# Routing a second expert layer by groups of two token tiles inside the stage before it

## What was changed

Routing of the second layer is cut into `choose`, `place` and `plan`. The first two run for one group of two tiles and stand in VectorE's order between the mixing of later groups. The table is now laid out as position by expert (8 columns, 1,152 rows), so a slot does not depend on the counts of all tiles; a pair is written as soon as its group is placed. GpSimd issues the scatters of groups 0 and 1 during mixing and of groups 2 and 3 behind it. After the plan, SyncE loads the rows of each tile as a column of its own (expert and chunk from the plan), six in front and the others by pairs during the expert stage. The up products of the shared expert's first half move between the groups on TensorE, its down products for the second half behind the experts; the first half's result is added by VectorE in place of GpSimd.

```diff
@@ -48,8 +48,9 @@
         self.extra = (TOK * top - experts) // P if own_tiles else 0
 
         self.tiles = self.main + self.last_round
-        self.cols = 64 if own_tiles else self.tiles
-        self.entries = TOK * self.cols if own_tiles else P * self.cols
+        self.cols = 64 if own_tiles else experts
+        self.width = 64 if own_tiles else self.tiles
+        self.entries = (TOK if own_tiles else TOK + P) * self.cols
...
+                def column(t, e, j, signal):
+                    sp.dma_start(table[y.n][:, t, :], tab_dram[y.n].rearrange("(j p c) w -> j p c w", p=P, c=y.cols)
+                                 [bass.ds(j, 1), :, bass.ds(e, 1), :].rearrange("j p c w -> p (j c) w")).then_inc(f[signal], 16)
+
+                def chunks(p):
+                    return [sp.value_load(chunk[0:1, bass.ds(p * 2 + h, 1)], min_val=0, max_val=NT) for h in range(2)]
+
                 def owners(p):
                     return [sp.value_load(owner[0:1, bass.ds(p * 2 + h, 1)], min_val=0, max_val=y.E - 1) for h in range(2)]
...
@@ -395,9 +406,15 @@
 
                     sp.wait_ge(job_full, done_count("x", B - 1))
                 else:
+                    for q in range(B):
+                        sp.wait_ge(f["x_ready"], q + 1)
+                        store_rows(y, q * QT, (q + 1) * QT)
                     sp.wait_ge(f["plan_ready"], 1)
+                early = []
                 for p in range(PAIRS):
                     own = None if y.own else owners(p)
+                    if not y.own:
+                        early.append((own, chunks(p)))
                     load_w(w13, wi, p, p, "ld_w13_", own)
                     load_w(w2, wo, p, p, "ld_w2_", own)
                 if y.own:
@@ -406,13 +423,17 @@
                         store_rows(y, b * QT, (b + 1) * QT)
                     sp.wait_ge(x3_ready, 1)
                     store_rows(y, NT - QT, NT)
+                sp.wait_ge(f["scattered"], 16 * NT * y.K)
+                if y.own:
+                    sp.dma_start(table[y.n][:].rearrange("p c w -> p (c w)"),
+                                 tab_dram[y.n][0:P * y.cols, :].rearrange("(p c) w -> p (c w)", p=P)).then_inc(f["tab_ld"], 16)
                 else:
-                    for q in range(B):
-                        sp.wait_ge(f["x_ready"], q + 1)
-                        store_rows(y, q * QT, (q + 1) * QT)
-                sp.wait_ge(f["scattered"], 16 * NT * y.K)
-                sp.dma_start(table[y.n][:].rearrange("p c w -> p (c w)"),
-                             tab_dram[y.n][0:P * y.cols, :].rearrange("(p c) w -> p (c w)", p=P)).then_inc(f["tab_ld"], 16)
+                    for t in range(2 * PAIRS):
+                        column(t, early[t // 2][0][t % 2], early[t // 2][1][t % 2], "tab_ld" if t < PAIRS else "tab_b")
+                    for p in range(PAIRS, 2 * PAIRS):
+                        own, part_of = owners(p), chunks(p)
+                        for h in range(2):
+                            column(2 * p + h, own[h], part_of[h], "tab_c")
 
                 def pair(p, s):
...
+                def columns_of_pair(p):
+
+                    own, part_of = owners(p), chunks(p)
+                    d = p - 2 * PAIRS
+                    if d > 1:
+                        sp.wait_ge(f[f"tab_d{d % 2}"], 32 * (d // 2))
+                    for h in range(2):
+                        column(2 * p + h, own[h], part_of[h], f"tab_d{d % 2}")
+
                 turns = (pairs - PAIRS) // PAIRS
-                with sp.Fori(0, turns) as it:
-                    for u in range(PAIRS):
-                        pair(it * PAIRS + u, u)
-                for p in range(turns * PAIRS, pairs - PAIRS):
+                if y.own:
+                    with sp.Fori(0, turns) as it:
+                        for u in range(PAIRS):
+                            pair(it * PAIRS + u, u)
+                for p in range(turns * PAIRS if y.own else 0, pairs - PAIRS):
                     pair(p, p % PAIRS)
+                    if not y.own:
+                        columns_of_pair(p + 2 * PAIRS)
                 if y.last_round:
                     n = sp.value_load(nextra[0:1, 0:1], min_val=0, max_val=y.tiles)
...
@@ -534,6 +571,11 @@
                 f = fs[y.n]
 
                 def fetch_tile(t):
+                    if not y.own and t in (PAIRS, 2 * PAIRS):
+                        gp.wait_ge(f["tab_b" if t == PAIRS else "tab_c"], 16 * (PAIRS if t == PAIRS else 2 * PAIRS))
+                    if not y.own and t >= 4 * PAIRS and t % 2 == 0:
+                        d = t // 2 - 2 * PAIRS
+                        gp.wait_ge(f[f"tab_d{d % 2}"], 32 * (d // 2 + 1))
...
-                gp.wait_ge(f["sh_free"], HT)
-                step.done(gp.tensor_scalar(sh_y[:], sh_y[:], tg[:, 2 + y.n:3 + y.n], None, ALU.mult))
-                gp.tensor_tensor(x_sb[:, 0:HT, :], x_sb[:, 0:HT, :], sh_y[:], ALU.add).then_inc(f["shared_added"], 1)
+                if y.own:
+                    gp.wait_ge(f["sh_free"], HT)
+                    step.done(gp.tensor_scalar(sh_y[:], sh_y[:], tg[:, 2 + y.n:3 + y.n], None, ALU.mult))
+                    gp.tensor_tensor(x_sb[:, 0:HT, :], x_sb[:, 0:HT, :], sh_y[:], ALU.add).then_inc(f["shared_added"], 1)
                 for t in range(NB, 9):
                     gp.wait_ge(f["xT2_full"], t - NB + 1)
...
@@ -672,16 +715,31 @@
                 step.wait()
                 gp.sem_inc(scaled, 1)
                 root(0, 1)
+                gp.wait_ge(blank, 32)
                 for g in range(B):
+                    ready = []
+                    if g > 1:
+                        ready = [(t, k) for t in range((g - 2) * QT, (g - 1) * QT) for k in range(L1.K)]
                     root(g, 3 * g + 2)
+                    if ready:
+                        gp.wait_ge(fs[1]["slots_ready"], g - 1)
+                        enter(L1, *ready[0])
                     if g + 1 < B:
                         root(g + 1, 3 * g + 3)
+                    if ready:
+                        enter(L1, *ready[1])
                     root(g, min(3 * g + 4, 3 * B))
+                    for t, k in ready[2:]:
+                        enter(L1, t, k)
+                for g in range(B - 2, B):
+                    gp.wait_ge(fs[1]["slots_ready"], g + 1)
+                    for t in range(g * QT, (g + 1) * QT):
+                        for k in range(L1.K):
+                            enter(L1, t, k)
 
             dispatch(L0)
             experts(L0)
             mixing()
-            dispatch(L1)
             experts(L1)
...
+            def choose(g):
+
+                f, E, K = fs[1], L1.E, L1.K
+                lo, hi = g * QT, (g + 1) * QT
+                pr, pk = probs[:, lo:hi, 0:E], picks[:, lo:hi, 0:E]
+                dve.wait_ge(f["r_act"], g + 1)
+                step.done(V.tensor_scalar(pr, pr, 1.0, None, ALU.add))
+                step.done(V.reciprocal(pr, pr))
+                step.done(V.tensor_tensor(pk, pr, bc(scal[:, 5:5 + E], 1, QT), ALU.add))
+                for i in range(lo, hi):
+                    step.add(V.max(top8[:, i, :], picks[:, i, 0:E]))
+                step.wait()
+                for i in range(lo, hi):
+                    step.add(V.max_index(idx8[:, i, :], top8[:, i, :], picks[:, i, 0:E]))
+                step.wait()
+                step.done(V.tensor_copy(idxf[:, lo:hi, :], idx8[:, lo:hi, :]))
+                for k in range(K):
+                    step.add(V.tensor_tensor(hot[:, lo:hi, k, 0:E], bc(iota_e[:, 0:E], 1, QT), bc(idxf[:, lo:hi, k], 2, E), ALU.is_equal))
+                step.wait()
+                V.tensor_tensor(member[:, lo:hi, 0:E], hot[:, lo:hi, 0, 0:E], hot[:, lo:hi, 1, 0:E], ALU.add).then_inc(f["mem_ready"], 1)
+                for k in range(K):
+                    step.add(V.tensor_tensor(hot2[:, lo:hi, k, 0:E], hot[:, lo:hi, k, 0:E], pr, ALU.mult))
+                step.wait()
+                for k in range(K):
+                    step.add(V.tensor_reduce(wts[:, lo:hi, k], hot2[:, lo:hi, k, 0:E], AX.X, ALU.add))
+                step.wait()
+                r = rsm[:, lo:hi]
+                step.done(V.tensor_tensor(r, wts[:, lo:hi, 0], wts[:, lo:hi, 1], ALU.add))
+                step.done(V.tensor_scalar(r, r, 1e-12, None, ALU.max))
+                step.done(V.reciprocal(r, r))
+                step.add(V.scalar_tensor_tensor(out=entry[1][:].bitcast(F32)[:, lo:hi, :, 2], in0=wts[:, lo:hi, 0:K], scalar=tg[:, 3:4],
+                                                in1=bc(r, 2, K), op0=ALU.mult, op1=ALU.mult))
+
+            def place(g):
+
+                f, E, K = fs[1], L1.E, L1.K
+                lo, hi = g * QT, (g + 1) * QT
+                pb = posb[:, lo:hi, 0:E]
+                dve.wait_ge(f["pos_full"], g + 1)
+                step.done(V.scalar_tensor_tensor(out=pb, in0=bank[7][:, lo * E:hi * E].rearrange("p (t e) -> p t e", e=E), scalar=float(L1.cols),
```

(293 more changed lines are left out.)

51 lines of the change are left out of this document (12 added, 39 removed).

## What the kernel has to compute

```python
def _L1_ffn_ref(x, gate_w, router_bias, W1, W3, W2, sw1, sw3, sw2):
    X = x.reshape(-1, D)
    logits = jnp.einsum('td,ed->te', X, gate_w)
    scores = jax.nn.sigmoid(logits)
    sel = scores + router_bias[None, :]
    _, idx = jax.lax.top_k(sel, K)                      # K = 2 of E = 8
    w = jnp.take_along_axis(scores, idx, axis=1)
    w = w / jnp.clip(jnp.sum(w, axis=-1, keepdims=True), 1e-12)
    gate_full = jnp.zeros((T, E)).at[jnp.arange(T)[:, None], idx].set(w)
    h1 = jnp.einsum('td,edh->eth', X, W1)
    h3 = jnp.einsum('td,edh->eth', X, W3)
    y = jnp.einsum('eth,ehd->etd', jax.nn.silu(h1) * h3, W2)
    out = jnp.einsum('etd,te->td', y, gate_full)
    shared = jnp.einsum('th,dh->td', jax.nn.silu(X @ sw1.T) * (X @ sw3.T), sw2)
    return out + shared
...
x = x + jnp.tanh(g_xattn[1]) * _L1_xattn_ref(_layernorm(x), ...)       # mix
x = x + jnp.tanh(g_ffn[1]) * _L1_ffn_ref(_layernorm(x), ...)
```

## Baseline

| what | us |
|---|---|
| median of 3 runs (624.02 to 628.3) | 626.51 |
| the profiled execution's own time | 625.65 |
| its span in the profile | 623.9 |
| TensorE busy in 557 to 606 (49 us, 18 expert tiles) | 47.62 |
| GpSimd's table scatters, both layers (48) | 49.8 |

### Its profile

One profiled execution on the slowest core, in us unless ns is written; L12 is line 12 of the kernel. 1 busy time (PEld: TensorE's weight loads), 2 busy tenths in 40 slices (PEclk: granted clock), 3 DMA queues, 4 the chain that ended last, 5 costly groups with the idle time before them and its releaser, 6 DMA issues.

```text
span 623.9 us, 10751 instructions
## 1 busy us (share of the span) xinstructions
PE 539.0 (86%) x3442; PEld 360.1 (58%) x3442; DVE 343.9 (55%) x1005; ACT 221.1 (35%) x442; POOL 314.9 (50%) x316
## 2 busy tenths in 40 slices
PE   3899999999899698997799999999939558959980
PEld 1566667676666554635577777777724444437750
DVE  6787888889785678411244444444405945123434
ACT  3266766757766132110133333332210232102320
POOL 2230241255325324776877777777741304778750
PEclk9989999999999789999699999999978759979995
DMA  8310110500000080000388888888636000816935
GB/s 294 130 35 3 36 35 2 180 1 3 1 3 1 21 256 1 1 2 11 88 267 266 261 259 261 268 255 260 203 118 249 1 1 7 271 54 207 313 119 203
DMA packets 40752, 77.14 MB, mean 124 GB/s; under 512 B 8802, under 2 KB 16682, under 8 KB 40576
## 3 DMA queue, kind: packets, MB, share of 16 engines
q1 hardware_dynamic: 31680, 63.82, 31.6%
q0 software_dynamic: 9024, 12.72, 6.7%
HBM read 69.79 MB, written 14.57 MB: 135 GB/s over the span
## 4 chain that ended last, share of the span: by engine, by line
PE 66%; POOL 9%; DVE 8%; DMA 8%; issue 5%; ACT 2%; SPq 0%; POOLq 0%; DVEq 0%; ACTq 0%
PE bank L1702 15%; PE bank L1720 10%; PE bank L1521 10%; POOL table L518 8%; PE bank L1507 6%; PE bank L1536 5%; PE bank L1674 4%; PE bank L1422 3%; PE bank L1710 3%; PE bank L1692 3%; PE bank L1430 2%; DMA stage<-rows_x,table_sb 2%; DMA stage<-token_y 2%; DMA token_y<-stage,table_sb 2%; DVE st L1134 1%
## 5 line engine op out<-in xcount | busy, mean ns | idle before, releaser
L1702 PE MATMUL bank<-stage 128*128 128x352 f32 x312 | 110.8, 479 | 0.5
L529 POOL DMA_INDIRECT token_y<-stage,table_sb x78 | 79.4, 1018 | 30.5 <-issue 19.0
L523 POOL DMA_INDIRECT stage<-rows_x,table_sb x78 | 79.9, 1024 | 27.9 <-issue 19.2
L786 DVE CUSTOM_DVE_ANT_0 stage<-bank,stage 128x512 f32<-128x512 f32 x128 | 80.8, 687 | 17.1 <-PE bank L1507 14.5
L1247 ACT ACTIVATE stage<-bank 128x512 f32<-128x512 f32 x128 | 69.7, 599 | 48.4 <-PE bank L1521 48.4
L1720 PE MATMUL bank<-stage,e_hT 88*128 88x256 f32 x312 | 81.4, 383 | 1.0 <-DVE e_hT L1071 1.0
L1521 PEld LDWEIGHTS bank<-ident,stage 128*128 128x128 f32 x512 | 55.5, 141 | 35.5 <-issue 33.0
L1064 DVE TENSOR_TENSOR e_h<-e_act,bank 128x176 f32<-128x176 f32 x78 | 26.3, 338 | 85.8 <-ACT e_act L1329 85.8
L1521 PE MATMUL bank<-ident,stage 128*128 128x128 f32 x512 | 70.4, 280 | 3.1 <-ACT stage L1247 2.7
L1720 PEld LDWEIGHTS bank<-stage,e_hT 88*128 88x128 f32 x312 | 60.0, 193 | 22.7 <-DVE e_hT L1071 1.5
L1674 PE MATMUL bank<-xnT,sh_in 128*128 128x512 f32 (+2 forms) x144 | 67.1, 623 | 0.0
(11 more groups left out here) (220 smaller groups left out, 721.5 us busy)
## 6 DMA issues: line engine op xcount, KB each, us to landing
stage<-in_w SPq DMA_DIRECT2D x30, 704.0 KB, 9.5
stage<-in_w SPq DMA_DIRECT2D x48, 352.0 KB, 4.2
stage<-token_y SPq DMA_DIRECT2D x4, 1024.0 KB, 8.0
stage<-in_w SPq DMA_DIRECT2D x18, 176.0 KB
stage<-in_ctxT SPq DMA_DIRECT2D x4, 512.0 KB, 5.7
stage<-in_mask SPq DMA_DIRECT2D x4, 512.0 KB, 7.9
rows_x<-xn SPq DMA_DIRECT2D x8, 256.0 KB, 7.8
stage<-token_y SPq DMA_DIRECT2D x4, 512.0 KB, 5.7
```

The lines of the kernel that those rows point to most:

```text
L523: gp.indirect_dma_start(out=xg[:, u, :], out_offset=None, in_=xn_dram[y.n][:, :], in_offset=bass.IndirectOffsetOnAxis(column[:, 0:1], 0), ...
L529: gp.indirect_dma_start(out=y_dram[y.n][:, :], out_offset=bass.IndirectOffsetOnAxis(column[:, 1:2], 0), in_=e_y[:, u, :], in_offset=None, ...
L786: V.tensor_tensor_reduce(out=z_sb[:, s % 2, j, :], in0=bank[j][:], in1=mask[:, b % 2, k // 4, :], scale=-1.0, scalar=BIG, op0=ALU.add, op1 ...
L1702: last = M.matmul(bank[2 + u % 2][:, 0:2 * I_EXP], xgT[:, u, c, :], w13[:, u, c, :], start=(c == 0), stop=(c == CC - 1))
```

## A guess before measuring

One chain from VectorE's mixing through routing and table load was to bound the kernel until the gather, then TensorE: plan near 538 plus 14.5 to 15 us, gather about 2 us later, experts unchanged, hence 628.5 us, range 621 to 636.

## Timing with the edit

Run time went up by 0.69%.

The changed kernel took 631.13 us (median of 20 runs, 626.33 to 638.22) beside 625.69 us of the kernel before on the same chip: a ratio of 1.0069, with a 95% interval of 1.0044 to 1.0094. It is slower by 0.4 to 0.9%. The ratio is that of the fast runs' means, and two of the changed kernel's 20 runs (638.02 and 638.22 us) are slow ones and not in it. Its profiled execution has a span of 629.7 us.

The account below looks back on a forecast made before the run.

Parts of the forecast that it names:

- the 2 us that it expected to lose: Second layer's first gather: forecast near 553, against 551.05 before, about 2 us later.
- The other course that it named: Routing on VectorE: it never waits for logits, plan ready at 532, kernel 622 us; no separate chance given.
- The saved scatters are spent on the plan's delay: Mixing to first gather: most scatters leave the chain, but plan near 538 against 527.5; gather about 2 us later.
- two terms: Before the second layer's first gather: plan ready near 538, against 527.5 before; then 14.5 to 15 us to the gather.
- The expert stage behind it is TensorE bound and should keep its length: Second layer's expert stage, after the first gather: TensorE sets its time, so its length should stay unchanged.
- The shared products moved to the end fit under the final stores and loads: Kernel's end: shared products moved behind the experts are hidden by final stores and loads; no size given.

## Review

### Why the prediction was right, and by which wrong step

The main cause of the slower time is the sync queue's instruction time in the expert stage. There the changed kernel loads each tile's table column by a DMA of its own, whose address needs an expert and a chunk in registers. With them a pair of tiles takes that queue 6.9 to 7.6 us, against the 5.0 us in which TensorE worked a pair off before, so the weights that the same queue issues come late: TensorE waits 6.6 us for them, and the stage lasts 56.9 us in place of 48.2. With constant addresses in that stage, and every DMA kept, no wait for weights was left, the stage took 46.5 us and the kernel 618.76 us, 0.9896 of the kernel before (0.9817 to 0.9975); in its profiled execution some 3 us were gained ahead of the second mixing stage, which the edit does not touch. With six more register loads per pair in the old kernel, and no new DMA, it took 631.98 us, 1.0086 (1.0050 to 1.0123), close to the changed kernel's 1.0069. With two of the small column DMAs per pair in the old kernel, and no register load for them, it took 626.34 us, 0.9993 (0.9959 to 1.0027).

The predicted time, 628.5 us with 621 to 636, held the measured 631.13, within 1% and a little slower. That was luck in good part: the 2 us that it expected to lose were to come from a later first gather, which did not come later, and the time was lost in the expert stage, to which it gave nothing. The other course that it named, a plan ready at 532 us and a kernel of 622, had the plan nearly right (530.1) and missed the time, since it too gave nothing to that stage. Its points:

- **"The saved scatters are spent on the plan's delay": nearly right in sum, but not for the reason given.** The last scatter was issued at 530.56 and left the critical chain. From the first group's shift to the first gather the kernel needed 65.1 us, where it had needed 66.4. The prediction put the gather 2 us later, it came 1.2 us sooner, which is within what two executions of the same code differed by (65.1 and 66.7 us). But the plan came only 2.6 us later than before, where 10 were forecast.
- **That sum was made of two terms mis-sized in opposite senses.** The plan was forecast near 538 and was ready at 530.1: routing a group took 4.2 us of VectorE and not 5.6 and the plan 3.7 and not 5.0, while VectorE waited 3.0 us for the third group's positions and 1.4 us for the last logits. From the plan to the gather 14.5 to 15 us were forecast and 19.1 passed: the register loads spread the first twelve weight loads over 11.2 us (8.9 before), the first columns were issued only at 544.0, and the third landed 3.1 us after its issue, for which 2 were taken.
- **"The expert stage behind it is TensorE bound and should keep its length": wrong, and this is the step that failed.** It judged the stage by TensorE's busy time in the old profile (47.6 of 49 us), and did not add up what the change puts on the queue that feeds TensorE. Four weight issues (1.9 us), two column issues (1.0) and six register loads (0.6 to 0.7 each) are about 7 us, more than the 5.0 that a pair has. The stage grew by 8.7 us, more than the whole slowdown.
- **"The shared products moved to the end fit under the final stores and loads": right.** From the last expert product to the end took 17.6 us, against 18.6.

The 65.1 us to the first gather hide the same cost once more. With constant addresses for the columns in front too, the twelve weight loads there were issued in 9.0 us in place of 11.2, the stretch took 62.6 us and the whole kernel 622.16 us, 0.9948 of the kernel before (0.9919 to 0.9977): routing inside the mixing stage is a gain, as long as the columns do not pay for their addresses on the weights' queue. These constants hold for one input alone, so that kernel shows the price and is no kernel to keep. Whether the columns in front add to the gain of those in the expert stage is not settled by the medians (622.16 and 618.76 us), whose intervals overlap.

On the price of a register load the Trainium skill, page "DMA: Bandwidth & Descriptors", section "Latency and other measured facts", gives a floor of about 600 ns for a `tensor_load`. The section does not say what that counts. In this trace the load instruction alone took 0.27 us, which is less, and 0.61 us on average over four loads with the arithmetic and the gaps behind each, which agrees.

### What to carry to other kernels

A queue that only issues DMAs has a budget as well: add up its instructions per tile, register loads included, and compare the sum with the time that the busiest engine takes for a tile. "Not counted as busy" in a profile does not mean free: here the queue's own timeline, the distance between its issues, was the place to read it. Where an address depends on data, two ways suggest themselves, and neither was run here: to load each register once and keep it (here a tile's expert is loaded once for its column and again for its weights), or to take the loads off the queue that feeds the bottleneck.

### What was not expected of the hardware

A DMA of 128 pieces of 16 bytes takes the sync queue hardly longer to issue than a large one (a median of 0.36 us beside 0.33 for a load of 176 or 352 KB), and two of them per pair in the old kernel changed the time by less than 0.5% either way (0.9959 to 1.0027). The two register loads for its address, 0.6 to 0.7 us each, were the larger part of its price. TensorE began the expert stage at 1.2 GHz (granted clock 0.50) in all six profiles. It had waited for the first rows 2.6 to 4.3 us in the three with the old order and 6.2 to 8.2 us in the three with the new one. In five the granted clock was 0.50 through the first 6 us; in the run with constant addresses in the expert stage alone it rose within them (0.78 on average), and its stage was 1.8 us shorter than with all columns constant (46.5 against 48.3 us).
